# Writing out the third stage's loops over ten supers on all five engines

**Trace summary.** The page is one execution under the profiler, slowest core; times in us unless marked ns, Lnnn a source line. Parts: engine busy times, 40 slices in busy tenths (PEclk is TensorE's granted clock), DMA queues, the critical chain, the costliest instruction groups (busy, mean ns, idle before and its releaser), DMA issues. The chain is left out here.

```text
span 3629.4 us, 136681 instructions
## 1 busy us (share of the span) xinstructions
PE 2469.1 (68%) x51693; PEld 2082.5 (57%) x51693; DVE 2742.7 (76%) x4277; ACT 1861.8 (51%) x5630; POOL 2112.7 (58%) x2028
## 2 busy tenths in 40 slices
PE   7957301377777777777777777777777776777860
PEld 7933201266666666666666666666666665666650
DVE  8999998677777777776777777777777767778854
ACT  0012300466565666665666665666656655667740
POOL 0013200477666766676767666776676666767736
PEclk9999755589888988888889888998898888989985
DMA  1053100488878877887778777888788878874443
GB/s 37 0 177 115 68 0 0 123 243 232 219 220 222 232 218 215 225 232 209 223 216 236 219 215 211 235 225 224 217 229 223 219 216 228 222 197 73 76 76 85
DMA packets 362255, 639.69 MB, mean 176 GB/s; under 512 B 123939, under 2 KB 219090, under 8 KB 361436
## 3 DMA queue, kind: packets, MB, share of 16 engines
q0 software_dynamic: 157264, 419.68, 41.9%
q1 hardware_dynamic: 190940, 200.51, 20.6%
q10 hardware_dynamic: 13360, 10.16, 0.8%
HBM read 546.59 MB, written 49.59 MB: 164 GB/s over the span
## 5 line engine op out<-in xcount | busy, mean ns | idle before, releaser
L819 POOL DMA_INDIRECT kv<-kv_tab,slot_idx x1912 | 1977.4, 1034 | 1094.0 <-issue 553.6
L921 PE MATMUL po<-ad,kv 128*32 128x128 f32 x30592 | 1116.1, 314 | 480.8 <-DMA ad<-at 464.5
L921 PEld LDWEIGHTS po<-ad,kv 128*32 128x32 f32 x30592 | 1049.7, 129 | 527.3 <-issue 520.8
L862 ACT ACTIVATE ex<-sx 32x128 f32<-32x128 f32 x3824 | 1176.3, 308 | 255.4 <-DVE sx L1075 211.9
L840 ACT ACTIVATE qd<-qt 32x256 f32<-32x256 f32 x956 | 395.9, 414 | 535.7 <-DVE qt L1009 352.1
L1016 DVE STREAM_TRANSPOSE kt<-kv 128x1024 f32<-128x1024 f32 x478 | 565.3, 1218 | 13.2 <-DMA kv<-kv_tab,slot_idx 13.2
L905 PE MATMUL ps<-kt,qd 128*32 128x64 f32 x15296 | 384.0, 228 | 203.2 <-issue 137.7
L905 PEld LDWEIGHTS ps<-kt,qd 128*32 128x32 f32 x15296 | 310.3, 113 | 269.5 <-issue 256.3
L1084 DVE TENSOR_TENSOR at<-ex,rm 128x512 f32<-128x512 f32 x478 | 308.9, 686 | 186.4 <-DMA ad<-at 185.7
L1027 DVE STREAM_TRANSPOSE mt<-po 128x256 f32<-128x256 f32 x239 | 105.7, 442 | 387.2 <-PE po L921 370.3
L1054 DVE TENSOR_REDUCE den<-ex 128x64 f32<-128x512 f32 x239 | 253.7, 1062 | 25.1 <-issue 12.8
(11 more groups left out here) (181 smaller groups left out, 2270.2 us busy)
## 6 DMA issues: line engine op xcount, KB each, us to landing
ad<-at SPq DMA_DIRECT2D x1912, 64.0 KB
kv<-kv_tab,slot_idx POOLq DMA_INDIRECT x1912
q_win<-q_rows SPq DMA_DIRECT2D x239, 128.0 KB
sums<-rows SPq DMA_DIRECT2D x239, 64.0 KB
kv_tab<-qkv SPq DMA_DIRECT2D x49, 256.0 KB, 2.0
q_rows<-zero ACTq DMA_DIRECT2D x1, 6528.0 KB, 28.2
firsts<-rows SPq DMA_DIRECT2D x239, 0.5 KB
sums<-zero ACTq DMA_DIRECT2D x1, 3264.0 KB, 11.4
```

What stands on the lines that cost most here:

```text
L819: gp.indirect_dma_start(out=kv[:, r, j, :], out_offset=None, in_=kv_tab, in_offset=bass.IndirectOffsetOnAxis(ap=slot_idx[:, k, j:j + 1].bi ...
L862: last = act.activation(ex[32 * q:32 * q + 32, k % 2, :, :, :].rearrange("p (f i) g h -> p i f g h", i=BT)[:, x], sx[32 * x:32 * x + 32, k ...
L921: last = pe.matmul(po[32 * x:32 * x + 32, k % 2, P * half:P * half + P], kv[:, k % RING, j, HD + g * DH:HD + (g + 1) * DH], ad[:, k % 2, : ...
```

**Timings so far.**

- median of three runs: 3620.43 us (3606.22 to 3623.99)
- the profiled execution's own time, its span: 3631.41 us, 3629.4 us
- instructions in the profile: 136,681
- PE, PEld: 2469.1 us (68%), 2082.5 us (57%), 51,693 instructions each
- DVE: 2742.7 us (76%), 4,277 instructions
- ACT: 1861.8 us (51%), 5,630 instructions
- POOL: 2112.7 us (58%), 2,028 instructions
- mean granted TensorE clock: 0.849
- instruction queues: 450 packets with 7.37 MB, 241 packets with 1.97 MB

**Task.**

```python
Q = (node_features @ Wq.T + bq).reshape(-1, NUM_HEADS, HEAD_DIM)
K = (node_features @ Wk.T + bk).reshape(-1, NUM_HEADS, HEAD_DIM)
V = (node_features @ Wv.T + bv).reshape(-1, NUM_HEADS, HEAD_DIM)
src = edges[:, 0]
tgt = edges[:, 1]
scores = jnp.einsum('ehd,egd->ehg', Q[src], K[tgt]) * scale
attn = jax.nn.softmax(scores, axis=-1)
msg = jnp.einsum('ehg,egd->ehd', attn, V[tgt]).reshape(-1, HIDDEN_DIM)
msg = msg + edge_emb[edge_types]
out_e = msg @ Wo.T + bo
messages = jax.ops.segment_sum(out_e, src, num_segments=N_NODES)
x = _layernorm(x + messages, axis=-1)
```

**Patch.** On each of the five engines the loop of 22 turns over ten supers and the two written-out parts around it become one Python loop over all supers, so that every super's instructions are written out once and the super's number is a constant in each of them. The functions `body` are not changed; `late` and `has` return for numbers what they did, and waits and addresses that were computed from the loop's register become constants. On SyncE:

```diff
-            LOOPS = (1, (NS - 2) // UNROLL)
...
                 for s in range(-3, 0):
                     body(-1, s + UNROLL)
-                for k in range(UNROLL):
-                    body(0, k)
-                with sp.Fori(*LOOPS) as i:
-                    for k in range(UNROLL):
-                        body(i, k)
-                for s in range(LOOPS[1] * UNROLL, NS + 5):
+                for s in range(NS + 5):
                     body(s // UNROLL, s % UNROLL)
                 sp.wait_ge(sums_out, 32 * NS)
```

More of the change, by code:

```diff
@@ L822, in body @@
                                                   bounds_check=N - 1, oob_is_err=False).then_inc(kv_in[2 * r + half], 16)
[L824 to L829, removed]
+                for s in range(NS):
                     body(s // UNROLL, s % UNROLL)
@@ L883, in _ @@
                 body(-1, UNROLL - 1)
[L884 to L889, removed]
+                for s in range(NS + 4):
                     body(s // UNROLL, s % UNROLL)
@@ L1097, in _ @@
                 body(-1, UNROLL - 1)
[L1098 to L1103, removed]
+                for s in range(NS + 3):
                     body(s // UNROLL, s % UNROLL)
```

**Predicted.** No engine is full in the third stage; a chain from VectorE through the ad transfers to TensorE and back sets the pace. Saving 60 us at turns and 5 us of register arithmetic gave 3555 us, 8 in 10 between 3500 and 3600.

**After the run.** Faster: a run takes 3.3% less time than it did.

The kernel takes 3502.21 us (3494.48 to 3508.20, four runs) against 3622.21 us for the kernel before on the same chip; the ratio is 0.9673, 95% interval 0.9645 to 0.9701, 120 us less. The profiled execution took 3500.2 us.

What follows compares the result with a forecast made beforehand.

Steps and rivals of the forecast that it cites:

- The jump back is what costs: Third stage, loop turn: TensorE's first score weights come 4.68 us after the value weights, read as instructions late after the branch.
- The price of a turn: Third-stage loop: the pair of supers at a turn takes 26.5 us against 23.3 us; 21 x 3.1 is 66 us.
- The gain of 65 us: Whole kernel: 60 us from the loop turns and 5 us from register arithmetic before waits.
- The wait for scores, 130 us in total: VectorE over the run: its 130 us waiting for scores has room for the 66 us of the turns.
- the next wait, for `ad`: Third-stage chain: the wait on the transfer of ad takes back some of the saved score wait, leaving 60 us.
- TensorE alone was blamed: Third stage, loop turn: TensorE is what is late, by 4.68 us, put down to issue and to no other engine.
- Register arithmetic: Before waits: register computations turn into constants, mostly beside the chain, saving 5 us.
- The other side: VectorE, ScalarE, GpSimd, SyncE programs now fetched: 0.5 us stall per super costs 120 us, ending at 3675 us; slower 0.05.
- The bytes: Instruction fetch: queue 8 already moves 7.37 MB, the loop body being fetched again every turn, so bytes should stay.

**Why the prediction was right in its mechanism and half right in its size.**

The change writes out the loops over ten supers in the third stage, on all five engines, and the kernel went from 3622.21 us to 3502.21 us (ratio 0.9673). The main cause: at each of 21 jumps back to the loop's start TensorE (4.6 us, and 2.4 us again 43 weight loads later) and SyncE (3.6 us behind its compare) stood still, waiting for nothing in the data, and the supers advance by a chain through both. Without the jumps VectorE's wait for scores fell from 135.0 us to 18.5 us over the run, and the first super of a turn from 16.68 us to 11.45 us; 22 x 5.2 is 115 of the 131 us of the two profiles.

- **The jump back is what costs.** The forecast said so from one late group of score weights. It was right, and is shown: TensorE's compare at the end of a turn takes 3.5 to 5.4 us in the 21 turns in which it jumps back and 0.08 us in the last, which goes straight on; with every turn written behind the other as a loop of one turn, so that none jumps back, the ratio was 0.9670, the whole gain. This agrees with the Trainium skill, "Runtime: NRT & Kernel Launch", section "Instruction fetch mechanics": instructions are prefetched in sequence only, in blocks of 16 KiB, and a taken branch out of the resident blocks has to wait for a fetch of its target. The trace agrees: TensorE's instruction queue moves 450 packets of 16 KB with the loop and 403 without, 47 more for 21 jumps; one packet lands 1.2 to 1.6 us before the end of each long compare, and one as long before the end of each second stop, so that the second stop too is a fetch. The blocks of 16 KiB do not hold for all: the queue of the other engines' code moves packets of 8 KB (186 with 1.52 MB). The page gives no duration.
- **The price of a turn, forecast as 3.1 us, is the term that was mis-sized.** The forecast compared one pair of supers across a jump (26.5 us) with one pair beside it (23.3 us). The supers alternate between long and short, 14.9 and 8.5 us there, and single pairs scatter: over 22 turns the pair at the jump takes 27.6 us (16.68 and 10.88) and two ordinary supers 22.6 us, so a turn costs 5.0 us. The other supers gave 19 us more, where the forecast had 5 us. The gain of 65 us that it forecast became 120 us, and the 3502.2 us lie at the very edge of its range of 3500 to 3600 us: in size it was held by the width of the range. The wait for scores, 130 us in total, was taken as an upper bound of which half would return; it nearly all did.
- **That the next wait, for `ad`, would take part of the gain** was right in kind: the waits for transfers grew by 36 us. But the wait for values, which the forecast left out, fell by 49 us. Slower values behind the jump do not explain it: at the lower clock (0.50, 1.2 GHz) their weight loads took 5.34 us in one turn, but 3.9 us in the mean of 21 jumps, less than the 4.5 us elsewhere, and over the run their matmuls were busy for 1116 us before and 1120 us after. Why this wait fell is open. The clock did suffer, 0.74 in the mean over the first super of a turn against 0.91 in the others, and with it the matmuls of scores, queries and block sums right behind the stops; how much of that lay on the chain was not separated.
- **TensorE alone was blamed; it is half of the story.** With TensorE's program alone written out the ratio was 0.9843, 57 us; with all but TensorE's 0.9939, 20 us; with TensorE's and SyncE's 0.9646, everything; with all but SyncE's 0.9860. The two stalls lie side by side, so that each hides the other: with TensorE in time, VectorE still waited 3.6 us per turn for the transfers of `ad` that SyncE issues. Had only TensorE been changed, the forecast of 65 us would have met the 57 us, by luck: its 3.1 us a turn was too small, and its one stall too few.
- **Register arithmetic, forecast at 5 us**, was not measured by itself: no run kept that of TensorE and SyncE without their jumps. On the other three engines it costs nothing that is seen: with it the ratio is 0.9646 and without it 0.9673, each known to 0.3%, some 11 us. For all five together the trace leaves it some 19 us at most, by which the supers away from the jumps got shorter.
- **The other side**, short programs that are kept between turns and would stall once streamed, did not come. GpSimd and VectorE do turn without a fetch, in 0.2 and 0.3 us, but SyncE (2.6 to 4.5 us) and ScalarE (2.4 to 4.3 us) were fetched again at every turn already. Written out, the supers away from the jumps got no longer (11.30 us before, 11.21 us after). The bytes, forecast to stay, fell: code fetches from 9.3 to 8.1 MB.
- **Open:** the 20 us with all but TensorE's program written out. Its profiled execution took 3632 us, as long as that of the kernel before, which was taken at another time, so the two traces cannot show them: the waits for scores are much the same (142 us and 135 us), and so are the first two supers of a turn together (27.4 and 27.6 us).

**What to carry to other kernels.**

A loop turn can show as an idle stretch put down to "issue" ahead of the first instruction of the body. Look at the compare that ends the turn and at the instruction behind it, when it is taken and when it is not, on every engine, the one that only issues transfers too, since stalls side by side hide each other and the gain comes when all those on the chain are gone. Write out only the programs on the chain: here TensorE and SyncE gave everything. Size such a cost from all turns, never from one, above all where iterations alternate. And when a kernel is meant to keep something, count it in the trace: a loop of one turn looked as if it kept the register arithmetic and did not.

**What the runs showed of the hardware.**

- A jump back over ten supers costs TensorE 3.8 to 6.0 us before the next weight load starts, and 1.4 to 3.3 us again 43 weight loads later; SyncE stands 2.6 to 4.5 us and ScalarE 2.4 to 4.3 us, VectorE 0.3 us and GpSimd 0.2 us. The Trainium skill, "Advanced Engine Details and Errata", section "Control Flow Timing", gives about 108 ns for a compare-and-branch; by that figure 21 jumps would be an estimate of 2 us, and the kernel is 120 us faster without them. Where the compare is not taken, SyncE goes on 0.10 us after its start, which agrees.
- TensorE's compare at a jump and its second stop each end 1.2 to 1.6 us after a packet of code has landed, in all 21 turns. SyncE's program is fetched again too: the queue with the other engines' code moves 248 packets with SyncE's loop alone and 186 with none, three more for each jump. With the loops of GpSimd, ScalarE and VectorE and no other it moves 179, no more than without loops.
- On GpSimd, ScalarE and VectorE the loops cost nothing that the kernel's time shows, although they turn as often. A turn has 335 recorded instructions on SyncE, 284 on ScalarE, 284 on VectorE and 213 on GpSimd; since ScalarE is stopped and VectorE is not, this count alone does not tell which program is fetched again, and why stays open.
